# Attention with graph layers: four buffers for the second layer's activations, a new order of the work on all four engines, and scores of the second token tile first

**Trace summary.** The page is one execution under the profiler, slowest core; times in us unless marked ns, Lnnn a source line. Parts: engine busy times, 40 slices in busy tenths (PEclk is TensorE's granted clock), DMA queues, the critical chain, the costliest instruction groups (busy, mean ns, idle before and its releaser), DMA issues.

```text
span 1053.1 us, 27818 instructions
## 1 busy us (share of the span) xinstructions
PE 1022.9 (97%) x8600; PEld 855.3 (81%) x8600; DVE 856.3 (81%) x3622; ACT 777.8 (74%) x2180; POOL 505.3 (48%) x668
## 2 busy tenths in 40 slices
PE   4999999999999999999999999999999999999997
PEld 3888888887888888888887878888887877999995
DVE  4859798989898988889898989898989787767554
ACT  3778787878787878787878787878787785656663
POOL 4524345454545454545454545454545352655443
PEclk9999999999999999999999999999999999999999
DMA  6990000000000000000000000000000022222227
GB/s 176 401 358 15 1 10 12 8 10 8 10 8 10 8 10 8 10 8 10 8 10 8 10 8 10 8 8 11 8 11 5 6 68 54 74 62 72 60 66 249
DMA packets 48965, 50.04 MB, mean 48 GB/s; under 512 B 20601, under 2 KB 39291, under 8 KB 48912
## 3 DMA queue, kind: packets, MB, share of 16 engines
q1 hardware_dynamic: 44592, 40.91, 12.7%
q0 software_dynamic: 4320, 8.47, 2.4%
HBM read 21.23 MB, written 28.58 MB: 47 GB/s over the span
## 4 chain that ended last, share of the span: by engine, by line
PE 78%; DVE 11%; ACT 3%; issue 3%; DMA 2%; SPq 2%; POOL 0%; POOLq 0%; DVEq 0%; ACTq 0%
PE bank L665 65%; DVE eb L1475 4%; DVE ea L1472 3%; PE bank L742 2%; PE bank L752 2%; PE bank L1025 2%; PE bank L753 2%; PE bank L755 2%; DVE nmax L1462 2%; PE bank L777 2%; ACT ea L1159 1%; ACT eb L1159 1%; DMA pairs<-zout,zin 1%; PE bank L1007 1%; DVE y_now L1502 1%
## 5 line engine op out<-in xcount | busy, mean ns | idle before, releaser
L535 POOL TENSOR_TENSOR ea<-ea,wgt 128x256 f32<-128x256 f32 x128 | 79.9, 624 | 273.1 <-DVE wgt L1484 273.0
L1462 DVE TENSOR_REDUCE nmax<-bank 128x1 f32<-128x128 f32 (+1 forms) x512 | 149.7, 347 | 22.3 <-PE bank L665 21.6
L1475 DVE SCALAR_TENSOR_TENSOR eb<-idw,ssum,eb 128x256 f32<-128x256 f32 x256 | 136.9, 570 | 0.0
L537 POOL TENSOR_TENSOR eb<-eb,wgt 128x512 f32<-128x512 f32 x128 | 133.9, 1046 | 0.0
L1159 ACT ACTIVATE eb<-bank,nmax 128x256 f32<-128x256 f32 x256 | 126.8, 495 | 0.0
L1129 ACT ACTIVATE gt<-bank 128x512 f32<-128x512 f32 (+1 forms) x256 | 112.7, 499 | 15.1 <-PE bank L755 12.9
L1159 ACT ACTIVATE ea<-bank,nmax 128x128 f32<-128x128 f32 x256 | 98.4, 385 | 27.1 <-DVE nmax L1462 22.3
L665 PE MATMUL bank<-qk 64*128 64x128 f32 (+1 forms) x1024 | 111.0, 341 | 0.0
L568 POOL DMA_INDIRECT pairs<-zout,zin x71 | 70.8, 997 | 78.7 <-DVE zout L1983 67.2
L665 PE MATMUL bank<-gt,vnat 128*64 128x256 f32 (+1 forms) x1024 | 107.2, 335 | 0.4 <-ACT gt L1129 0.4
L665 PE MATMUL bank<-gt,g 128*64 128x256 f32 (+1 forms) x1024 | 92.2, 327 | 0.3 <-ACT g L1129 0.3
(11 more groups left out here) (241 smaller groups left out, 3007.2 us busy)
## 6 DMA issues: line engine op xcount, KB each, us to landing
slots<-gu_lo SPq DMA_DIRECT2D x33, 520.0 KB, 15.0
zin<-slots SPq DMA_DIRECT2D x71, 65.0 KB, 1.9
got<-pairs SPq DMA_DIRECT2D x8, 512.0 KB, 6.0
zin<-in_guT SPq DMA_DIRECT2D x14, 216.0 KB, 2.8
raw_gu<-in_guT SPq DMA_DIRECT2D x8, 352.0 KB, 3.0
out<-x_all SPq DMA_DIRECT2D x7, 256.0 KB, 3.5
pairs<-zout,zin POOLq DMA_INDIRECT x71, 2.3
dn<-in_downT SPq DMA_DIRECT2D x2, 512.0 KB, 15.7
```

The costliest lines, as they stand in the source:

```text
L535: nc.gpsimd.tensor_tensor(ea[:, s], ea[:, s], wgt[:, s, 0:2].unsqueeze(2).to_broadcast([P, 2, P]), ALU.mult)
L537: nc.gpsimd.tensor_tensor(eb[:, s], eb[:, s], wgt[:, s, 2:4].unsqueeze(2).to_broadcast([P, 2, 2 * P]), ALU.mult).then_inc(p_g.sem, 1)
L1462: done = V.tensor_reduce(nmax[:, n % 3, i:i + 1], score_bank(n, a)[:, TILE_SCORES[t]], X, ALU.max, negate=True)
L1475: done = V.scalar_tensor_tensor(eb[:, s, a, :], idw[:, :], ssum[:, s, 2 + a:3 + a], eb[:, s, a, :], ALU.mult, ALU.max, accum_out=den[:, s, ...
```

**Timings so far.**

- time, median of 3: 1054.04 us (1053.72 to 1056.16)
- profiled execution, its own time: 1054.87 us
- span of its profile: 1053.1 us
- PE (TensorE matmul) busy: 1022.9 us, 97%
- PEld (TensorE weight load) busy: 855.3 us, 81%
- DVE (VectorE) busy: 856.3 us, 81%
- ACT (ScalarE) busy: 777.8 us, 74%
- POOL (GpSimd) busy: 505.3 us, 48%
- granted TensorE clock: 1.00 throughout

**Task.**

```python
xn = layer_norm(layernorm(x)) * gamma_in                 # 16 x 256 x 128
q, k, v = heads(xn @ Wq) * scale, heads(xn @ Wk), heads(xn @ Wv)
attn = softmax(where(causal_mask, mask_value, q @ k.T))  # per head 256 x 256
out = attn @ v
adj = clip(attn + eye(n), 0.0, 1.0)
deg = sum(adj, axis=-1, keepdims=True)
feats = v
for l in range(2):
    h = feats @ gnn_w[l] + gnn_b[l]
    h = adj @ h / deg
    feats = gelu(h + feats)
out = out + feats @ lin_w + lin_b
x = x + layer_norm(merge_heads(out) @ Wo) * gamma_out
x = x + moe(rmsnorm(layernorm(x)))                       # 8 experts, top 2
```

**Patch.** The activation of the second graph layer (f2T) gets one buffer for each of its four groups instead of two in turn. All eight output_graph products of a batch then stand in the next batch. Every bank is assigned anew, and the lists of steps of TensorE, ScalarE, VectorE and GpSimd are put in a new order. GpSimd's degree products come earlier for some pairs (ahead of the graph scaling of the same pair for 0, 3, 4 and 7). The score products take token tile 1 before tile 0. The number and the sizes of the instructions stay as they are.

```diff
@@ -198,7 +198,7 @@
...
-f2T = at("f2T", [P, 2, 2 * TOKENS])
+f2T = at("f2T", [P, DOUBLES, 2 * TOKENS])
...
@@ -319,18 +319,18 @@
...
-SCORE_BANKS = ((1, 5), (4, 6), (3, 2), (0, 5), (3, 0), (5, 4), (6, 5), (6, 3))
-QK_AT = ((3, 0), (3, 0), (2, 0), (0, 0), (4, 0), (0, 0), (1, 0), (4, 0))
...
+SCORE_BANKS = ((0, 1), (2, 5), (1, 3), (0, 4), (2, 1), (4, 0), (0, 4), (1, 2))
+QK_AT = ((5, 0), (4, 0), (3, 0), (0, 0), (6, 0), (1, 0), (3, 0), (3, 0))
...
@@ -580,29 +580,36 @@
 
+        if routed is not None:
+            a_f2.wait(pool, b - 1, 3)
+            gate_up_low(b - 1)
         if after is not None:
             deviation(b + 1, 0, 3)
-        if routed is not None:
-            gate_up_low(b - 1)
+        d_e.wait(pool, b, 1)
+        degrees(b, 0)
         graph(b, 0)
-        degrees(b, 0)
         graph(b, 1)
+        if after is not None:
+            deviation(b + 1, 1, 7)
         graph(b, 2)
         degrees(b, 1)
+        degrees(b, 2)
+        d_e.wait(pool, b, 4)
+        s_deg.wait(pool, b, 1)
+        degrees(b, 3)
         graph(b, 3)
-        degrees(b, 2)
-        degrees(b, 3)
+        d_e.wait(pool, b, 5)
+        degrees(b, 4)
@@ -725,7 +732,7 @@
...
-        for t in range(TILES):
+        for t in (1, 0):
             for a in range(2):
...
@@ -819,8 +826,7 @@
...
-                f2T[:, n // 2 % 2, n % 2 * TOKENS:(n % 2 + 1) * TOKENS], False,
-                n == PAIRS - 1).then_inc(s_og.sem, 1)
+                f2T[:, n // 2, n % 2 * TOKENS:(n % 2 + 1) * TOKENS], False, n == PAIRS - 1).then_inc(s_og.sem, 1)
@@ -831,142 +837,142 @@
 
         a_v.wait(pe, b, 1)
         scores(b, 0)
-        d_z2.wait(pe, b - 1, 3)
+        d_z2.wait(pe, b - 1, 4)
         scores(b, 1)
         a_zt.wait(pe, b - 2, 1)
+        values_transposed(b, 0)
         queries_keys(b, 2)
         if routed is not None:
-            d_z2.wait(pe, b - 1, 4)
             logits(b - 2, psum(LOGITS_AT, LOGITS))
+        if before is not None:
+            output_attended(b - 1, 5)
+        a_exp.wait(pe, b, 1)
         queries_keys(b, 3)
-        a_exp.wait(pe, b, 1)
-        values(b, 1)
         if before is not None:
-            output_graph(b - 1, 4)
+            output_graph(b - 1, 0)
+            output_graph(b - 1, 1)
+        scores(b, 2)
         d_ch.wait(pe, b - 2, 1)
-        scores(b, 2)
         scores(b, 3)
-        if before is not None:
-            output_attended(b - 1, 3)
-            output_attended(b - 1, 4)
         a_exp.wait(pe, b, 3)
+        values_transposed(b, 1)
+        a_vt.wait(pe, b, 1)
         queries_keys(b, 4)
...
         if before is not None:
-            output_graph(b - 1, 5)
+            output_attended(b - 1, 6)
+            output_graph(b - 1, 2)
+            output_graph(b - 1, 3)
         a_exp.wait(pe, b, 5)
-        values_transposed(b, 0)
+        queries_keys(b, 5)
+        a_exp.wait(pe, b, 6)
         transposes(b, 0)
         if before is not None:
+            output_graph(b - 1, 4)
+            output_attended(b - 1, 7)
+            output_graph(b - 1, 5)
             output_graph(b - 1, 6)
-        a_vt.wait(pe, b, 1)
+        degrees(b, 0)
+        a_qk.wait(pe, b, 6)
         values(b, 2)
-        values(b, 3)
-        values_transposed(b, 1)
+        a_exp.wait(pe, b, 8)
+        transposes(b, 1)
         a_gt.wait(pe, b, 1)
-        degrees(b, 0)
...
-        a_exp.wait(pe, b, 11)
+        a_gt.wait(pe, b, 3)
+        queries_keys(b, 7)
+        if routed is not None:
+            places(b - 2, psum(PLACES_AT, PLACES))
+        a_exp.wait(pe, b, 12)
         scores(b, 6)
-        a_gt.wait(pe, b, 3)
+        values_transposed(b, 2)
+        a_d.wait(pe, b, 2)
         transposes(b, 3)
+        a_qk.wait(pe, b, 8)
+        layer1(b, 0)
         d_yT.wait(pe, b - 1, 1)
         output_start(b)
-        if before is not None:
-            output_natural(b - 1, psum(Y_NOW_AT, TOKENS))
-        a_exp.wait(pe, b, 12)
-        queries_keys(b, 7)
+        degrees(b, 2)
+        a_vt.wait(pe, b, 3)
+        degrees(b, 3)
         output_attended(b, 0)
-        a_gt.wait(pe, b, 4)
-        degrees(b, 2)
-        degrees(b, 3)
+        a_exp.wait(pe, b, 13)
+        d_z1.wait(pe, b, 1)
+        transposes(b, 4)
         differences(b, 2)
         differences(b, 3)
-        d_y.wait(pe, b - 1, 1)
         scores(b, 7)
-        a_d.wait(pe, b, 2)
-        transposes(b, 4)
+        if before is not None:
+            a_exp.wait(pe, b, 14)
+            output_natural(b - 1, psum(Y_NOW_AT, TOKENS))
         output_attended(b, 1)
         output_attended(b, 2)
-        a_exp.wait(pe, b, 14)
...
+        layer2(b, 1)
+        differences(b, 7)
         layer1(b, 2)
-        degrees(b, 7)
         if after is not None:
-            x_transposed(b + 1)
-        differences(b, 7)
-        d_z1.wait(pe, b, 3)
-        layer2(b, 1)
+            values(b + 1, 0)
+            queries_keys(b + 1, 0)
+        layer1(b, 3)
         if after is not None:
-            a_d.wait(pe, b, 7)
-            queries_keys(b + 1, 0)
-        output_graph(b, 0)
-        layer1(b, 3)
+            queries_keys(b + 1, 1)
+        d_z2.wait(pe, b, 2)
         layer2_in(b, 2)
         if after is not None:
-            a_qk.wait(pe, b + 1, 1)
-            queries_keys(b + 1, 1)
-            d_z2.wait(pe, b, 2)
-            values(b + 1, 0)
-        output_graph(b, 1)
+            values(b + 1, 1)
         layer2_in(b, 3)
         layer2(b, 2)
         layer2(b, 3)
-        output_graph(b, 2)
         if before is not None:
             tokens_transposed(b - 1, psum(Z_T_AT, TOKENS))
-        output_graph(b, 3)
...
     def gelu2(b, d):
         d_z2.wait(act, b, d + 1)
-        nc.scalar.activation(f2T[:, d % 2, :], z2[:, d % 2, :], ACT.Gelu,
+        nc.scalar.activation(f2T[:, d, :], z2[:, d % 2, :], ACT.Gelu,
                              bias=gb[:, 1:2]).then_inc(a_f2.sem, 1)
...
+        if before is not None and after is not None:
...
         gelu2(b, 2)
         if before is not None:
             tokens_transposed(b - 1, psum(Z_T_AT, TOKENS))
-        s_og.wait(act, b, 4)
         gelu2(b, 3)
@@ -1543,97 +1555,91 @@
         if after is not None:
             norm_step(b + 1, 3)
         maxima(b, 3, 1)
+        adjacency(b, 2)
+        if after is not None:
+            norm_step(b + 1, 4)
+        weights(b, 2)
+        adjacency(b, 3)
+        maxima(b, 4, 0)
+        maxima(b, 4, 1)
+        maxima(b, 5, 0)
+        difference(b, 0)
+        weights(b, 3)
         if routed is not None:
             choose(b - 2, 'index')
-        adjacency(b, 2)
-        p_deg.wait(dve, b, 1)
-        adjacency(b, 3)
-        difference(b, 0)
-        weights(b, 2)
-        maxima(b, 4, 0)
-        maxima(b, 4, 1)
+        maxima(b, 5, 1)
         attended(b, 0)
-        weights(b, 3)
-        if after is not None:
-            norm_step(b + 1, 4)
-        maxima(b, 5, 0)
-        maxima(b, 5, 1)
-        p_deg.wait(dve, b, 2)
+        difference(b, 1)
+        if routed is not None:
+            choose(b - 2, 'hot')
+        attended(b, 1)
         adjacency(b, 4)
+        weights(b, 4)
+        if before is None:
+            folded_values()
...
```

More of the change, by code:

```diff
@@ L603, in batch @@
                 graph(b, 6)
+                d_e.wait(pool, b, 8)
+                degrees(b, 7)
                 graph(b, 7)
-                degrees(b, 7)
                 if before is not None:
@@ L879, in batch @@
                 scores(b, 5)
+                differences(b, 0)
+                a_qk.wait(pe, b, 7)
+                transposes(b, 2)
+                a_exp.wait(pe, b, 9)
+                degrees(b, 1)
                 if before is not None:
-                    output_attended(b - 1, 5)
-                queries_keys(b, 6)
+                    output_graph(b - 1, 7)
+                differences(b, 1)
+                a_exp.wait(pe, b, 10)
+                values(b, 3)
                 if before is None:
@@ L933, in batch @@
[L933 to L937, removed]
+                output_attended(b, 3)
+                d_y.wait(pe, b - 1, 1)
+                transposes(b, 5)
+                degrees(b, 5)
+                a_exp.wait(pe, b, 15)
+                layer1(b, 1)
+                if after is not None:
+                    a_g1.wait(pe, b, 1)
+                    x_transposed(b + 1)
@@ L938, in batch @@
+                differences(b, 4)
                 differences(b, 5)
                 layer2(b, 0)
+                d_z1.wait(pe, b, 2)
+                values_transposed(b, 3)
+                layer2_in(b, 1)
+                if after is not None:
+                    d_xt.wait(pe, b + 1, 1)
+                transposes(b, 6)
+                d_z2.wait(pe, b, 1)
+                degrees(b, 6)
+                output_attended(b, 4)
+                a_g1.wait(pe, b, 2)
+                degrees(b, 7)
@@ L1097, in _ @@
             x_transposed(0)
+            d_xt.wait(pe, 0, 1)
+            values(0, 0)
             pe.wait_ge(k_low, 2)
```

(117 more changed lines are left out.)

132 lines of the change are left out of this document (37 added, 95 removed).

**After the run.** The kernel now needs 1.1% less time.

The changed kernel takes 1044.08 us (median of 6 runs, 1042.14 to 1044.38) against 1054.55 us of the kernel before in the same rounds: a ratio of 0.9894 with a 95% interval of 0.9884 to 0.9904, 10.5 us less. The span of the profiled execution went from 1053.1 to 1042.1 us. The number of instructions did not stay as it was: the new order of ScalarE makes it switch its function tables 32 times more, 2212 instructions of ScalarE instead of 2180, and ScalarE is busy for 824.1 us instead of 777.8.

What follows compares the result with a forecast made beforehand. TensorE, nearly full, was taken as the bound, with gaps of 4.4 us in a 53.5 us batch (at most 70 us in all). A fifth back, 0.9 us times 15 batches, about 13 us, gave 1041 us, range 1020 to 1062.

Steps and rivals of the forecast that it cites:

- No work goes away, so only TensorE's gaps can shrink: Loop over batches: TensorE has a matmul for 57.64 of 58 us; no engine loses work, so only TensorE's gaps can shorten.
- The gaps are 4.4 us of 53.5, so 70 us is the most an order can give: Per batch: weight loads idle 4.0 us, scores wait 0.4 us for the y_now copy; over 16 batches at most 70 us.
- A fifth of the 4.4 us comes back, 0.9 us per batch: Loop over batches: the new order returns 0.9 us of TensorE's gaps per batch, about 13 us over 15 batches.
- The new order mostly moves VectorE's lateness to other steps: Loop: VectorE, filled for 51.3 of 58 us, can't follow much faster, so its lateness mostly moves to other steps.
- The four buffers and the order of the score tiles remove no work: Second-layer activation buffers (f2T) and score products in the loop: these two parts by themselves remove no work.
- The end gains two products outside the loop, under 1 us: End of the last batch: two output products are added outside the loop, costing under 1 us.
- The other side: first scores wait 1 us longer per batch: Batch start: scores wait for layer two's last sum, banks change hands later; TensorE stalls 1 us more, about 1069 us; slower 0.23.

**Why the prediction held, and where its sum was wrong.**

The time fell from 1054.55 to 1044.08 us because the loop over the batches got shorter, from 53.47 to 52.48 us a batch, and the main cause that the runs show is that VectorE no longer sets the pace of a stretch of each batch. In the kernel before, the chain of waits ran for about 7 us of each batch through VectorE and ended in a wait of 0.4 us of TensorE. In the changed kernel the profile names no wait of TensorE in the loop at all. Two additions at that stretch, each made to both kernels, tell the two limits apart:

- 0.7 us of reductions more on VectorE per batch cost the kernel before 8.5 us (period 54.01 us) and the changed one nothing (1043.77 us, period 52.48 us).
- 0.44 us of transposes more on TensorE per batch cost the changed kernel 7.6 us (period 52.93 us), the full price. They cost the kernel before 3.6 us. In its one traced execution they fitted into the wait and the period stayed at 53.47 us; four others took some 4 us longer than that one, and why is open.

How much of the 0.99 us per batch is VectorE's is shown in part only. The wait of 0.43 us is. The other 0.56 us stands in small pieces, most of them between groups of matmuls, for which the profile names no wait; whether VectorE's lateness made them or the old order of TensorE's own list is not separated.

The forecast was 1041 us, between 1020 and 1062, faster with a chance of 0.65. The measured 1044.08 us lies within it, on the forecast side, with 10.5 us gained where 13 were forecast.

- **No work goes away, so only TensorE's gaps can shrink.** Right for TensorE: the sum of matmul starts to next starts fell from 53.48 to 52.48 us per batch with the same matmuls. ScalarE did get work, 32 table loads or 41 us in all, which stayed off the chain in the loop.
- **The gaps are 4.4 us of 53.5, so 70 us is the most an order can give.** This term was mis-sized: idle time of the weight loads was taken for idle time of TensorE. The kernel before has 0.36 us without a matmul in 58. At 417.25 us of its trace, TensorE works through the score products for 0.87 us while the loads behind them idle for 0.33 us:

```profile
417.19 0.53 PEld L665 LDWEIGHTS bank<-qk 64*128 64x128 f32 x8
417.25 0.87 PE L665 MATMUL bank<-qk 64*128 64x128 f32 x8
...
418.05 0.14 PEld L752 LDWEIGHTS bank<-ident,ea 128*128 128x128 f32 x1 [0.33 <-issue]
```

  The changed kernel still has 1.5 us of such idle time in a batch while added matmuls count in full. At the pace of TensorE's new list there is nothing more for the other engines' orders to give; the change gave 53.47 - 52.48 = 1.0 us per batch. Whether another order of TensorE's own list would be faster was not tried.
- **A fifth of the 4.4 us comes back, 0.9 us per batch.** The size was nearly right (0.99 us), by luck: a guessed share of a quantity that doesn't measure TensorE's room.
- **The new order mostly moves VectorE's lateness to other steps.** True for a single repair, not for the whole. With the copy for which TensorE waited put earlier in the kernel before, and nothing else, the 0.43 us wait vanished, 0.32 us came back at two later steps, and the time was 1054.24 us (ratio 0.9993, 0.9985 to 1.0002). With all four lists reordered together the lateness left the chain (VectorE's share of it 11% before, 1% after).
- **The four buffers and the order of the score tiles remove no work.** Right: the buffers alone gave a ratio of 1.0003 (0.9994 to 1.0012), the tile order alone 1.0012 (1.0002 to 1.0022), and undoing the tile order in the changed kernel left it at 0.9905 (0.9887 to 0.9923) of the kernel before. The buffers are needed all the same: as the lists stand, the output products could not wait for the next batch without them. That these products fill gaps there was argued and not tested.
- **The end gains two products outside the loop, under 1 us.** The two products cost 0.6 us, as forecast; what the step left out is larger. The loop gained 13.1 us and the part behind it lost 2.6. In the last batch the clock granted to TensorE fell to its level of 1.2 GHz for about 6.8 us, behind waits for ScalarE of 0.6 and 1.2 us, and 40 matmuls there took 1.8 us longer than in the kernel before, more than the 0.5 us by which that batch came out longer. Behind it, 1.5 us more went to the experts' steps, for a cause that is open.
- **The other side: first scores wait 1 us longer per batch.** It did not happen; the profile names no wait of TensorE in the loop. That a new order of one engine can cost this much and more is shown by GpSimd's put alone into the kernel before: 2.1 us more per batch, 1089.18 us.

Which of the moves on TensorE, ScalarE and VectorE is needed stays open. GpSimd's order is not: with its old order put back in the changed kernel the time was 1044.2 us and the period 52.48 us, although VectorE was busy for 1.9 us more of 58.

**What to carry to other kernels.**

Before you count gaps as room, find out which engine sets the pace: add a little work to one engine, then the same to its rival, and see which one lengthens the period. Add it where you suspect the limit, since the answer holds for that stretch, and time several executions beside the traced one, since the two can differ (here by 4 us of 1055). Idle time of the weight loads is not idle time of TensorE. When another engine sets the pace, closing one gap may only move it, so judge an order by the period and not by the wait that vanished. Once the loop runs at TensorE's pace, some spare time on the others costs nothing (here 0.7 us of added reductions, or 1.9 us of slower adjacency steps on VectorE in 58 us); a step that TensorE needs early is another matter: one late activation cost 72 us.

**What the runs showed of the hardware.**

- VectorE's instruction with two inputs in SBUF, on 128x256, took 477 ns with GpSimd idle, 833 ns on average beside GpSimd's degree product and 1250 ns beside its scaling of 128x512. VectorE's subtraction with one input in PSUM and one in SBUF took 413 ns alone and 415 ns beside GpSimd (means of the kernel before). The Trainium skill, page "SBUF — State Buffer", section "SBUF: two separate sides", says that a VectorE instruction with two SBUF inputs and a GpSimd instruction that reads SBUF share a pair of ports as an exclusive lock, and that the one which starts second is blocked until the other is done. These numbers agree.
- A load of ScalarE's tables took 1283 ns, and a switch 1313 ns (median) from the end of the activation before it to the start of the next. The Trainium skill, page "ScalarE: Activation LUTs", section "What ACT_TABLE_LOAD costs", has the same 1283 ns, but with a drain 2.66 us for a switch; the drain doesn't show between activations here, and the measurement decides.
- With 32 more such loads, 41 us, ScalarE was busy for 49.5 of 58 us and off the chain in the loop; taking them out by a later first activation made the kernel 72 us slower. 28 of these are TensorE busy for longer with the same matmuls, at a mean granted clock of 0.979 instead of 0.995.
- In the last batch of the changed kernel the granted clock went to 0.50 at 859 us, behind idle times of TensorE of 0.6 and 1.2 us, and was back at 0.99 between 865 and 867 us. 32 matmuls on 64-column weights took 3.77 us, partly at that level, and 2.82 us at full clock in the kernel before. The kernel before kept its clock through idle times of 0.5 and 1.6 us.
- The order of the two score products' tiles leaves a pair's block of score products on TensorE as long as it was: 6.16 us for eight pairs with tile 0 first and 6.14 us with tile 1 first.
